# A four-layer transformer stack on one core: experts rewritten in turns, weights transferred one stage ahead, rotation moved to VectorE

## The chip, the cores and the metric

One core of one Trainium2 chip runs one program. The metric is the device time of that program in microseconds (us), median of several executions; one further execution was profiled. Every time below comes from that profiled execution unless it is called a median.

## The reference

The input is `x`, 16 sequences of 256 tokens of width 128. Four layers follow one another; each is adaLN-modulated attention and then an adaLN-modulated feed-forward part, with gates `ga`, `gb` from the condition `c`.

```
mod = (_silu(L_c) @ L_wmod).reshape(L_c.shape[0], 6, 1, -1)
sa, ca, ga, sb, cb, gb = (mod[:, 0], ..., mod[:, 5])
ga = (2 * (ga >= 0) - 1) * jnp.maximum(jnp.abs(ga), 0.25)     # gb likewise
x = x + ga * attention(_layernorm(x) * (1 + ca) + sa)
x = x + gb * ffn(_layernorm(x) * (1 + cb) + sb)
```

Two of the eight parts matter most here. The feed-forward part of layer 0 is a mixture of 8 experts, computed for all tokens, with the best 2 weighted:

```
gu = jnp.einsum('th,ehn->ten', flat, gate_up_proj) + gate_up_bias
gate = jnp.minimum(gu[..., :I], LIMIT)
up = jnp.clip(gu[..., I:], -LIMIT, LIMIT)
glu = gate * jax.nn.sigmoid(gate * ALPHA)
down = jnp.einsum('tei,eih->teh', (up + 1.0) * glu, down_proj) + down_bias
```

The feed-forward part of layer 2 is itself two rounds of windowed attention, with normalised and rotated queries and keys (`q * cos * scale + rotate_half(q) * sin * scale`), and a gated GELU perceptron.

## The kernel before

`x` stays in SBUF for the whole program. The program is a sequence of stages, and each stage is a block in which every engine walks its own list of instructions; a barrier stands between stages, and the semaphores of the finished stage are cleared there. The stages are: constants (`cst`), then for each layer a gates stage (`gates_phase`), an attention stage and a feed-forward stage. In the order of time they are `cst`, gates, `a0`, `f0` (the experts), gates, `a1`, `f1`, gates, `a2`, `w0`, `g0`, `w1`, `g1`, gates, `a3`, `f3`, store. `w` is the windowed attention of layer 2 and `g` its perceptron. Each stage goes over the 16 sequences, two token tiles of 128 each.

A gates stage has TensorE multiply one-hot matrices with the layer's gate rows (32 matmul instructions, line 192) so that each of 16 rows is repeated on all 128 partitions, and ScalarE and VectorE copy the eight banks out (lines 200 and 206). Each compute stage then loads its own weights over SyncE's queue (`load`, line 1320) and waits for them before the first normalisation.

Most stages run "in turns" (`all_turns`): a table in `ORDERS` lists the steps of one turn, and a step `(k, kind, ...)` belongs to the sequence that entered `k` turns ago, so that three or four sequences are in flight. Every engine filters the same list, so the table sets the order on each engine. The experts' stage `f0` is older: `walk` merges two lists, a front (normalisation, router, weights of the experts) and a back (eight experts, then the sum), by weights in `WEIGHTS["f0"]`; its loop takes two sequences in one pass. For each expert in `f0` before:

- TensorE makes four `gates`/`ups` products (256 columns each, line 2679) in two rings of two banks, and later four down products (line 2689).
- VectorE adds the bias to the gate half and cuts it at 7 (`f_gate`, line 2784, two instructions of 256 columns); ScalarE moves the up half out of PSUM with its bias (`f_up_raw`, line 2711, two instructions) and takes a tanh of the gate (line 2715).
- VectorE clamps the up half (`f_up`, line 2803) and makes `f_glu` (line 2807); GpSimd multiplies the two into `f_hidden` (line 2731); VectorE adds the weighted down product to `f_mixed` (line 2795, two instructions).

In a `w` stage, for each of two token tiles, VectorE sums squares (`w_total`, line 3139), GpSimd takes the power -0.5 (`w_inverse`, line 3086), VectorE normalises the keys (`w_raw`, line 3146), multiplies by the cosines (`w_by_cos`, line 3151), GpSimd multiplies by the sines in two halves (`w_by_sin`, line 3094), and VectorE adds both (line 3159, "rotate"). The transposed keys are copied out of PSUM by VectorE (`w_kT`, line 3165).

`PairAttention` (stages `a0` and `a3`) has VectorE clear the packed queries, the packed keys and the value tiles at its start (lines 967 to 976).

## Time and profile before

| | us |
|---|---|
| median of 3 executions | 4540.35 (4538.03 to 4540.85) |
| profiled execution, its own time | 4530.99 |
| its span | 4529.2 |
| `cst` to the start of `a0` (gates from 25.76) | 0 to 36.17 |
| `a0` | 36.17 to 1100.91 |
| `f0`, first instruction to last | 1104.06 to 1671.44 |
| `a1` (gates from 1673.96) | 1684.59 to 2399.02 |
| `f1` | 2401.63 to 2690.26 |
| `a2` (gates from 2693.49) | 2704.64 to 2877.27 |
| `w0`, `g0` | 2879.85 to 3259.65, 3262.64 to 3381.96 |
| `w1`, `g1` | 3384.36 to 3768.13, 3771.11 to 3901.17 |
| `a3` (gates from 3903.52) | 3913.82 to 4369.11 |
| `f3` | 4371.90 to 4517.77 |

Over the whole span TensorE is busy 79%, VectorE 70%, ScalarE 45% and GpSimd 16%. These are averages over stages that have different limits, so each stage is read by itself. A busy TensorE is not one at its peak: matmuls are pipelined, and their ends are modelled.

### The profile page before, as it was taken

How to read it: one execution, taken by the hardware profiler on the slowest of the kernel's cores; microseconds unless marked ns; L12 is line 12 of the kernel's file. 1: busy time of each engine (PE TensorE's matmuls, PEld its weight loads, DVE VectorE, ACT ScalarE, POOL GpSimd, SP SyncE). 2: the span in 40 equal slices, each digit the busy share in tenths (PEclk: the TensorE clock that was granted, in tenths of full speed). 3: DMA queues.
4: the chain of work that ended last, by engine and by line, in shares of the span. 5: the costliest groups of instructions: out<-in, count | busy, mean ns of one | idle time of the engine just before them, and what ended most of it. 6: DMA issues, size and time to landing. Idle time of an engine off the chain costs nothing. (4 is left out here: it accounts for less than half of the span.)

```text
span 4529.2 us, 98041 instructions
## 1 busy us (share of the span) xinstructions
PE 3590.2 (79%) x35493; PEld 2519.5 (56%) x35493; DVE 3180.6 (70%) x7416; ACT 2042.7 (45%) x4132; POOL 744.9 (16%) x580
## 2 busy tenths in 40 slices
PE   5899989997877768999994446699778996677776
PEld 3555555554666655766773335366565665444444
DVE  5777777774777765666666867688657885677767
ACT  2566666664333333444453323366416662244431
POOL 0000000000323220000000001365306660000000
PEclk7899999998989998999997768799899998788878
DMA  1000000001000000000000000000000000000000
GB/s 48 3 4 5 4 4 4 4 4 31 1 1 0 1 25 1 2 2 2 2 1 6 0 4 0 13 1 0 5 13 1 0 0 5 4 3 3 3 7 19
DMA packets 29284, 26.15 MB, mean 6 GB/s; under 512 B 14324, under 2 KB 24296, under 8 KB 28776
## 3 DMA queue, kind: packets, MB, share of 16 engines
q1 hardware_dynamic: 28904, 20.90, 1.6%
q8 instruction: 261, 4.28, 0.4%
q14 instruction: 119, 0.97, 0.1%
HBM read 16.82 MB, written 2.10 MB: 4 GB/s over the span
## 5 line engine op out<-in xcount | busy, mean ns | idle before, releaser
L1031 DVE TENSOR_REDUCE a_row_max<-a_to_dve_bank 128x4 f32<-128x1024 f32 (+1 forms) x512 | 625.4, 1222 | 162.7 <-PE a_to_dve_bank L825 148.1
L926 ACT ACTIVATE a_probs<-a_to_act_bank 128x1024 f32<-128x1024 f32 x512 | 515.6, 1024 | 351.7 <-PE a_to_act_bank L825 175.8
L881 PE MATMUL a_outs<-a_probs,a_v 128*32 128x128 f32 x8192 | 328.5, 288 | 1.6 <-ACT a_featured L935 0.9
L1594 ACT ACTIVATE a_probs<-a_scores_bank,a_shift 128x256 f32<-128x256 f32 (+1 forms) x512 | 210.9, 451 | 142.9 <-DVE a_shift L1651 141.5
L843 PE MATMUL a_to_dve_bank<-a_kT,a_qT 64*128 64x256 bf16 (+1 forms) x2560 | 217.2, 267 | 66.1 <-DVE a_row_max L1031 55.6
L276 POOL TENSOR_TENSOR a_rstd<-a_var,a_power 128x2 f32<-128x2 f32 x64 | 44.7, 699 | 1330.8 <-DVE a_var L250 1330.8
L881 PEld LDWEIGHTS a_outs<-a_probs,a_v 128*32 128x32 f32 x8192 | 206.3, 113 | 97.6 <-issue 64.6
L3057 ACT ACTIVATE w_probs<-w_scores_bank,w_shift,w_inverse 128x128 f32<-128x128 f32 x512 | 189.7, 470 | 152.7 <-DVE w_shift L3176 152.6
L1604 ACT COPY a_probsT<-a_turned_bank 128x512 f32<-128x512 f32 x192 | 116.4, 606 | 248.8 <-PE a_turned_bank L1518 248.8
L3094 POOL TENSOR_TENSOR w_by_sin<-w_raw,w_turned_tables 128x512 f32<-128x512 f32 x128 | 221.8, 1753 | 29.6 <-DVE w_raw L3146 29.6
L3086 POOL TENSOR_TENSOR w_inverse<-w_total,w_power 128x16 f32<-128x16 f32 x64 | 184.5, 2899 | 230.0 <-DVE w_total L3141 229.9
L862 PE MATMUL a_to_act_bank<-a_qT,a_kT 64*128 64x128 bf16 (+1 forms) x1792 | 209.4, 313 | 15.4 <-issue 11.0
L2731 POOL TENSOR_TENSOR f_hidden<-f_up,f_glu 128x512 f32<-128x512 f32 x128 | 162.1, 1267 | 256.5 <-DVE f_glu L2807 256.5
L2711 ACT ACTIVATE f_up_raw<-f_ups_bank,f_b_up 128x256 f32<-128x256 f32 x256 | 106.1, 465 | 184.6 <-PE f_ups_bank L2679 184.6
L2689 PE MATMUL f_downs_bank<-f_w_down,f_hidden 128*128 128x128 f32 x1024 | 150.7, 296 | 42.7 <-POOL f_hidden L2731 42.7
L945 POOL TENSOR_TENSOR a_packed_q<-a_rest_q,a_packed_q 128x512 bf16<-128x512 f32 (+1 forms) x64 | 50.6, 791 | 792.1 <-ACT a_packed_q L911 792.1
L843 PEld LDWEIGHTS a_to_dve_bank<-a_kT,a_qT 64*128 64x128 bf16 x2560 | 85.4, 98 | 169.0 <-DVE a_row_max L1031 104.5
L917 ACT COPY a_qT<-a_to_act_bank 128x2048 bf16<-128x2048 bf16 (+1 forms) x96 | 151.6, 1580 | 60.3 <-PE a_to_act_bank L773 60.0
L2689 PEld LDWEIGHTS f_downs_bank<-f_w_down,f_hidden 128*128 128x128 f32 x1024 | 139.4, 206 | 59.8 <-POOL f_hidden L2731 55.5
L2679 PE MATMUL f_gates_bank<-f_hT,f_w_in 128*128 128x256 f32 x512 | 154.4, 429 | 17.9 <-DVE f_gate L2784 17.9
L276 POOL TENSOR_TENSOR f_rstd<-f_var,f_power 128x2 f32<-128x2 f32 x48 | 34.7, 724 | 747.1 <-DVE f_var L250 747.1
L1633 DVE TENSOR_TENSOR a_qk<-a_proj_bank,a_qk_bias 128x512 f32<-128x512 f32 x128 | 88.3, 690 | 94.8 <-PE a_proj_bank L1494 94.6
(396 smaller groups left out, 8949.5 us busy)
## 6 DMA issues: line engine op xcount, KB each, us to landing
a_qT<-a_maxT SPq DMA_DIRECT2D x192, 8.0 KB
a_qT<-a_maxT SPq DMA_DIRECT2D x192, 2.0 KB
f_w_in<-in_L_gate_up SPq DMA_DIRECT2D x1, 2048.0 KB
out<-res_x SPq DMA_DIRECT2D x1, 2048.0 KB, 8.7
cst_wmod<-in_L_wmod SPq DMA_DIRECT2D x4, 384.0 KB, 4.5
a_w<-in_L_w SPq DMA_DIRECT2D x1, 1536.0 KB, 6.3
w_w<-in_L_wqkv SPq DMA_DIRECT2D x2, 768.0 KB, 4.3
g_w<-in_L_w SPq DMA_DIRECT2D x2, 341.0 KB
```

What stands on the lines that cost most here:

```text
L843: mm = pe.matmul(bank[:, c:c + w], self.qT[slot][r, row + u, qt * P:(qt + 1) * P], self.kT[slot][r, (row + u) // a.sets, 0:w], start=(u == ...
L862: mm = pe.matmul(out, self.kT[slot][r, head, keys], self.qT[slot][r, 4 * c + u:4 * c + u + units, queries], start=(u == 0), stop=True, ski ...
L881: mm = pe.matmul(self.outs[32 * u:32 * u + 32, col:col + P], self.v[slot][:, kb, 2 * head + half, :], self.probs[n % 4][:, half, u * P:(u ...
L926: to_act.emptied(self.nc.scalar.activation(self.probs[exps % 4][:, :, :].rearrange("p a q -> p (a q)"), bank[:, :], ACT.Exp, scale=self.a. ...
L1031: to_dve.emptied(dve.tensor_reduce(self.row_max[:, qt, :, row:row + units], bank[:, :].rearrange("p (a u k) -> p a u k", a=2, u=units), AX ...
L1594: ins = self.nc.scalar.activation(self.probs[n % 2][:, c, i * w:(i + 1) * w], bank[:, c * 512 + i * w:c * 512 + (i + 1) * w], ACT.Exp, bia ...
L2679: mm = pe.matmul(bank[:, c * TOK:(c + 1) * TOK], w_in[:, e, (first + c) * P:(first + c + 1) * P], h.hT[bo][:, :], start=(c == 0), stop=Tru ...
L2689: mm = pe.matmul(bank[:, t * P:(t + 1) * P], hidden[e % 4][:, c, t * P:(t + 1) * P], w_down[:, e * C + c, :], start=(t == 0 and c == 0), s ...
L2731: pool.tensor_tensor(hidden[e % 4][:, :, :], up[e % 4][:, :, :], glu[e % 4][:, :, :], ALU.mult).then_inc(hidden_ready, 1)
L3057: ins = self.nc.scalar.activation(self.probs[t][:, c, g, :], scored[:, at_bank:at_bank + P], ACT.Exp, bias=self.shift[:, t, c, g:g + 1], s ...
L3086: pool.tensor_tensor(self.inverse[slot][:, t, :, :].rearrange("p c h -> p (c h)"), self.total[slot][:, t, :, :].rearrange("p c h -> p (c h ...
L3094: last = pool.tensor_tensor(self.by_sin[t][:, :, :, here], self.raw[turn.slot(k, 2)][t][:, :, :, there], self.turned_tables[:, :, 1, t, he ...
```

## The change

**Transfers ahead.** A tile `arena` in two halves holds the weights. The even stages use one half, the odd stages the other, and each stage's SyncE issues the transfers of the next stage's weights (`load_ahead`) and waits for them before its end. The stages' own waits for their weights go. The sequences' middle results `y` of layer 2, three of `a0`'s `probs` tiles and `heads_outT` share the arena. Tables that had to be padded with zeros by VectorE come padded from memory.

**No gate stages.** The constants' stage no longer builds one-hot matrices. The first stage writes the gate rows and layer 1's modulation rows to DRAM, and reads them back repeated over the partitions; each later gate tile is transferred in the stage before its use. `a0` waits for the first gates only at its first `out` step. `f1` finds its rows in the arena and has no row matmuls and no eight ScalarE copies.

**Experts in turns.** `f0` becomes the class `ExpertsFfn` with its own table `ORDERS["f0"]`, three sequences deep. ScalarE takes the gate half out of PSUM as `short = relu(7 - gate)`, then a sigmoid instead of a tanh; VectorE multiplies (`lit`, `hidden`), and GpSimd makes only the `rstd`. The router's weights come from a sigmoid and three more small VectorE instructions in each sequence.

**Rotation on VectorE.** In `w`, the products with the sines move from GpSimd to VectorE, and the copy of the transposed keys from VectorE to ScalarE; the table of `w` is a new one. In `a0` and `a3` the clearing of packed queries and value tiles moves from VectorE to GpSimd.

```diff
+ARENA = (5280, 6320)
...
+def load_ahead(sp, ahead, pairs):
+
+    load(sp, ahead, pairs)
+    if pairs:
+        sp.wait_ge(ahead, 16 * len(pairs))
...
-def gates_phase(nc, layer, res):
...
+        gates = {1: (1, 0), 2: (1, 1), 3: (2, 0), 4: (2, 1), 5: (3, 0), 9: (3, 1)}
+        constants_phase(nc, dram, res, weights[0].pairs)
+        for n, (layer, _, run) in enumerate(stages):
             res["mod"] = res["mods"][layer]
-            attention(nc, dram, res)
-            ffn(nc, dram, res)
+            coming = list(weights[n + 1].pairs) if n + 1 < len(stages) else []
+            if n in gates:
+                coming.append(gate_pair(res, *gates[n]))
+            run(weights[n], coming)
...
+            if a.name == "a0":
+                sp.dma_start(res["gate_dram"].rearrange("l g (b d) -> b l g d", b=BATCH),
+                             res["gate_rows"][0:BATCH, :, :].rearrange("b l (g d) -> b l g d", g=2)).then_inc(written, 16)
+                sp.dma_start(res["mod_dram"].rearrange("(b n) -> b n", b=BATCH),
+                             res["mod_rows"][0:BATCH, 0, :, :].rearrange("b n d -> b (n d)")).then_inc(written, 16)
+                sp.wait_ge(written, 2 * 16)
+                load(sp, at.gates_ready, [gate_pair(res, 0, g) for g in range(2)])
+            load(sp, ahead, coming)
...
+            elif kind == "gate":
+                e, = at
+                bank = gates.take(act)
+                shorted[e] = gates.empty()
+
+                self.deep(act, self.hidden_ready, turn, k, e)
+                for c in range(self.C):
+                    ins = self.nc.scalar.activation(self.short[e % self.DEEP][:, c, :], bank[:, c * TOK:(c + 1) * TOK], ACT.Relu,
+                                                    bias=self.below[:, e, c:c + 1], scale=-1.0)
+                gates.emptied(ins)
...
+            elif kind == "sigmoid":
+                e, = at
+                act.wait_ge(self.gates.free, shorted[e])
+                self.nc.scalar.activation(self.sig[e % self.DEEP][:, :, :], self.short[e % self.DEEP][:, :, :], ACT.Sigmoid,
+                                          bias=self.sig_bias[:, 0:1], scale=-self.ALPHA).then_inc(self.sig_ready, 1)
...
+            elif kind == "lit":
+                e, = at
+                dve.wait_ge(self.clamped, self.nth(turn, k, e))
+                dve.wait_ge(self.sig_ready, self.nth(turn, k, e))
+                dve.tensor_tensor(self.lit[e % DEEP][:, :, :], self.sig[e % DEEP][:, :, :], self.raised[e % DEEP][:, :, :],
+                                  ALU.mult).then_inc(self.lit_ready, 1)
+            elif kind == "hidden":
+                e, = at
+                dve.wait_ge(self.lit_ready, self.nth(turn, k, e))
+                self.deep(dve, self.downs.full, turn, k, e)
+
+                dve.scalar_tensor_tensor(out=self.hidden[e % DEEP][:, :, :], in0=self.short[e % DEEP][:, :, :], scalar=self.LIMIT,
+                                         in1=self.lit[e % DEEP][:, :, :], op0=ALU.subtract, op1=ALU.mult).then_inc(self.hidden_ready, 1)
...
-            elif kind == "sin":
-                t, = at
-                pool.wait_ge(self.unit_ready, self.nth(turn, k, t))
-                self.past(pool, self.rotated_ready, turn, k, 1, QT, t + 1)
-                for half in range(2):
-                    here, there = slice(H * half, H * half + H), slice(H - H * half, 2 * H - H * half)
-                    last = pool.tensor_tensor(self.by_sin[t][:, :, :, here], self.raw[turn.slot(k, 2)][t][:, :, :, there],
...
+            elif kind == "sin":
+                t, = at
+                dve.wait_ge(self.unit_ready, self.nth(turn, k, t))
+                for half in range(2):
+                    here, there = slice(H * half, H * half + H), slice(H - H * half, 2 * H - H * half)
+                    last = dve.tensor_tensor(self.by_sin[t][:, :, :, here], self.raw[slot][t][:, :, :, there],
```

How the change moves instructions is shown at three places. First VectorE in the experts' stage, in the part behind the loop, before. `f0_gate1` is the buffer of expert 1 and of expert 5 (four buffers each), and a row reads line, operation, output from inputs, columns, and how often it stands in a row.

```order
L2795 SCALAR_TENSOR_TENSOR f0_mixed1<-f0_downs_bank1,f0_half_weight1,f0_mixed1 128x128 x2
L2784 TENSOR_SCALAR f0_gate1<-f0_gates_bank1,f0_b_in 128x256 x2
L2803 TENSOR_SCALAR f0_up0<-f0_up_raw0 128x512
L2807 SCALAR_TENSOR_TENSOR f0_glu0<-f0_tanh0,f0_gate0 128x512
L2795 SCALAR_TENSOR_TENSOR f0_mixed1<-f0_downs_bank0,f0_half_weight1,f0_mixed1 128x128 x2
L2784 TENSOR_SCALAR f0_gate2<-f0_gates_bank0,f0_b_in 128x256 x2
```

The same engine and stage now, in the turn ahead of the loop:

```order
L2878 SCALAR_TENSOR_TENSOR f0_hidden3<-f0_short3,f0_lit3 128x512
L2871 TENSOR_TENSOR f0_lit0<-f0_sig0,f0_raised0 128x512
L2865 TENSOR_SCALAR f0_raised1<-f0_up_raw1 128x512
L2878 SCALAR_TENSOR_TENSOR f0_hidden0<-f0_short0,f0_lit0 128x512
L2871 TENSOR_TENSOR f0_lit1<-f0_sig1,f0_raised1 128x512
L2886 SCALAR_TENSOR_TENSOR f0_mixed1<-f0_downs_bank0,f0_minus_weight1,f0_mixed1 128x128 x2
L2865 TENSOR_SCALAR f0_raised2<-f0_up_raw2 128x512
```

VectorE no longer empties the gate banks, and has the product `hidden` in its own list in place of GpSimd's; it no longer keeps one fixed distance between the steps of an expert.

Second, ScalarE in the same stage. Before, behind one sequence's router step:

```order
L2715 ACTIVATE f0_tanh3<-f0_gate3 128x512
L2711 ACTIVATE f0_up_raw0<-f0_ups_bank0,f0_b_up 128x256 x2
L2715 ACTIVATE f0_tanh0<-f0_gate0 128x512
L2711 ACTIVATE f0_up_raw1<-f0_ups_bank1,f0_b_up 128x256 x2
L2715 ACTIVATE f0_tanh1<-f0_gate1 128x512
```

Now:

```order
L2771 ACTIVATE f0_short1<-f0_gates_bank1,f0_below 128x256 x2
L2763 ACTIVATE f0_odds<-f0_lowered 128x16
L2785 ACTIVATE f0_sig0<-f0_short0,f0_sig_bias 128x512
L2779 ACTIVATE f0_up_raw1<-f0_ups_bank1,f0_b_up 128x256 x2
L2771 ACTIVATE f0_short2<-f0_gates_bank0,f0_below 128x256 x2
L2779 ACTIVATE f0_up_raw2<-f0_ups_bank0,f0_b_up 128x256 x2
L2785 ACTIVATE f0_sig1<-f0_short1,f0_sig_bias 128x512
```

Both halves of an expert's PSUM output are now emptied by ScalarE, four instructions of 256 columns instead of two.

Third, VectorE in the first window stage, at the rotation of one tile. Before (GpSimd's sines are not in VectorE's list):

```order
L3146 TENSOR_TENSOR w0_raw00<-w0_raw00,w0_inverse0 128x512
L3146 TENSOR_TENSOR w0_raw01<-w0_raw01,w0_inverse0 128x512
L3151 TENSOR_TENSOR w0_by_cos0<-w0_raw00,w0_turned_tables 128x1024
L3159 TENSOR_TENSOR w0_by_cos0<-w0_by_cos0,w0_by_sin0 128x1024
```

Now:

```order
L3283 TENSOR_TENSOR w0_heads_out0<-w0_outs_bank0,w0_share 128x2x4x64
L3254 TENSOR_TENSOR w0_by_sin1<-w0_raw11,w0_turned_tables 128x16x32 x2
L3246 TENSOR_TENSOR w0_by_cos1<-w0_raw11,w0_turned_tables 128x1024
L3262 TENSOR_TENSOR w0_by_cos1<-w0_by_cos1,w0_by_sin1 128x1024
L3288 COPY w0_heads_outT<-w0_misc_bank0 128x512
```

Two products of 512 columns now stand ahead of each product with the cosines on VectorE, and its copies to `w_kT` are gone.

## Rows read from the trace of the kernel before

**Rows 1.** Busy time by stage: `f0`, `a1`, `w0` (window, us, then each engine).
```profile
1118.00:1671.00 553.00, 432.34 (x2240) 363.76 (x2240) 417.38 (x1248) 180.62 (x400) 173.25 (x144) 0.91 0.00 1
1694.00:2399.00 705.00, 648.92 (x6496) 483.67 (x6496) 425.72 (x880) 316.36 (x1216) 11.13 (x16) 0.95 0.01 2
2888.00:3260.00 372.00, 325.29 (x2752) 222.71 (x2752) 294.87 (x416) 232.55 (x528) 209.20 (x112) 0.97 0.00 0
```
**Rows 2.** Timeline from the experts through the gates to `a1`.
```profile
1673.96 8.55 PEld L192 LDWEIGHTS gt_rows<-res_gate_rows,res_one_hot 128*128 128x128 f32 x32 [4.36 <-issue]
...
1684.59 0.06 DVE L234 MEMSET a_idle<- 128x2 f32 x1 [0.94 <-PEq L66]
...
1694.34 0.49 DVE L243 BATCH_NORM_STATS2 a_stats<-res_x 128x6 f32<-128x128 f32 x2 [9.66 <-DMA a_bias<-in_L_wo_bias]
```
**Rows 3.** Timeline: VectorE's first wait for weights in `f0`, `f1`, `a2`, `w0`, `g0`, `f3`.
```profile
1117.98 0.18 DVE L2743 TENSOR_SCALAR f_b_up<-f_b_in 128x16 f32<-128x16 f32 x1 [13.49 <-DMA f_b_down<-in_L_down_bias]
...
2407.82 0.55 DVE L2024 TENSOR_REDUCE f_qw_top<-f_raw_gate 128x24 f32<-128x384 f32 x1 [4.82 <-DMA f_raw_down<-in_L_ffn_w_down]
...
2709.36 0.49 DVE L243 BATCH_NORM_STATS2 a_stats<-res_x 128x6 f32<-128x128 f32 x2 [4.57 <-DMA a_bias<-in_L_wo_bias]
...
2886.11 0.23 DVE L3113 SCALAR_TENSOR_TENSOR w_turned_tables<-w_tables,w_scales 128x64 f32<-128x64 f32 x1 [5.55 <-DMA w_tables<-in_c_rotary]
...
3267.50 0.23 DVE L3375 COPY g_upper<-res_y 128x128 f32<-128x128 f32 x1 [4.15 <-DMA g_affine<-in_L_affine]
...
4376.22 0.49 DVE L243 BATCH_NORM_STATS2 f_stats<-res_x 128x6 f32<-128x128 f32 x2 [3.87 <-DMA f_route_scale<-in_L_ffn_route_scale]
```
**Rows 4.** Timeline in `a0`: GpSimd's first `rstd`, SyncE's first transfers of `maxT`.
```profile
46.05 0.69 POOL L276 TENSOR_TENSOR a_rstd<-a_var,a_power 128x2 f32<-128x2 f32 x1 [45.61 <-DVE a_var L250]
...
101.94 4.52 SPq L959 DMA_DIRECT2D a_qT<-a_maxT  x6
```
**Rows 5.** Groups by line in the experts' stage (busy us, mean ns, idle before).
```profile
L2784 DVE TENSOR_SCALAR f_gate<-f_gates_bank,f_b_in 128x256 f32<-128x256 f32 x256 | 111.6, 478 | 31.4 <-issue 22.3 <-PE f_gates_bank L2679 5.0 <-DVE f_weightT L2773 0.9
L2807 DVE SCALAR_TENSOR_TENSOR f_glu<-f_tanh,f_gate 128x512 f32<-128x512 f32 x128 | 87.5, 684 | 0.0
L2795 DVE SCALAR_TENSOR_TENSOR f_mixed<-f_downs_bank,f_half_weight,f_mixed 128x128 f32<-128x128 f32 x256 | 77.5, 344 | 40.8 <-PE f_downs_bank L2689 39.7
...
L2689 PE MATMUL f_downs_bank<-f_w_down,f_hidden 128*128 128x128 f32 x1024 | 150.7, 296 | 42.7 <-POOL f_hidden L2731 42.7
...
L2711 ACT ACTIVATE f_up_raw<-f_ups_bank,f_b_up 128x256 f32<-128x256 f32 x256 | 106.1, 465 | 184.6 <-PE f_ups_bank L2679 184.6
L2715 ACT ACTIVATE f_tanh<-f_gate 128x512 f32<-128x512 f32 x128 | 80.6, 630 | 146.8 <-DVEq L2788 146.6
```
**Rows 6.** Timeline of `f0`: TensorE's last product of a pass, VectorE's first instruction of the next.
```profile
1407.36 1.03 PE L2679 MATMUL f_ups_bank<-f_hT,f_w_in 128*128 128x256 f32 x4
1410.38 0.88 DVE L2784 TENSOR_SCALAR f_gate<-f_gates_bank,f_b_in 128x256 f32<-128x256 f32 x2 [3.69 <-issue]
```
**Rows 7.** Groups by line in `w0`.
```profile
L3159 DVE TENSOR_TENSOR w_by_cos<-w_by_cos,w_by_sin 128x1024 f32<-128x1024 f32 x32 | 51.5, 1609 | 0.6
L3146 DVE TENSOR_TENSOR w_raw<-w_raw,w_inverse 128x512 f32<-128x512 f32 x32 | 29.6, 925 | 2.6 <-POOL w_inverse L3086 2.0 <-DVE res_y L3196 0.2
L3165 DVE COPY w_kT<-w_misc_bank 128x512 f32<-128x512 f32 x32 | 21.8, 681 | 1.1 <-PE w_misc_bank L2946 1.0
```
**Rows 8.** Timeline of one turn of `w0`: GpSimd's power and sines, VectorE beside them.
```profile
2999.71 5.76 POOL L3086 TENSOR_TENSOR w_inverse<-w_total,w_power 128x16 f32<-128x16 f32 x2 [7.28 <-DVE w_total L3141]
...
3005.12 0.69 DVE L3146 TENSOR_TENSOR w_raw<-w_raw,w_inverse 128x512 f32<-128x512 f32 x1
...
3009.03 4.40 POOL L3094 TENSOR_TENSOR w_by_sin<-w_raw,w_turned_tables 128x512 f32<-128x512 f32 x2 [0.63 <-DVE w_raw L3146]
...
3010.32 1.98 DVE L3159 TENSOR_TENSOR w_by_cos<-w_by_cos,w_by_sin 128x1024 f32<-128x1024 f32 x1
...
3016.80 1.22 DVE L3159 TENSOR_TENSOR w_by_cos<-w_by_cos,w_by_sin 128x1024 f32<-128x1024 f32 x1
```

810 lines of the change are left out of this document (418 added, 392 removed).

## The prediction, made before the result was known

> **What bounds the kernel now.** I read the busy times by stage first, since the change touches some stages only [rows 1]. In the experts' stage `f0` no engine is full: of 553 us TensorE is busy 432 (78%), VectorE 417 (75%), ScalarE 181, GpSimd 173. So order and waits set its time. The groups by line name the waits: TensorE stands 42.7 us ahead of the down products until GpSimd has made `f_hidden`, VectorE 40.8 us ahead of `f_mixed` until those products are there, and VectorE 22.3 us ahead of `f_gate` for nothing that the trace shows [rows 5]. The timeline places the last: at the end of a pass of the loop VectorE and TensorE have both run dry, and VectorE's next instruction comes 3.69 us later [rows 6]. In the window stage TensorE is busy 325 of 372 us (87%), VectorE 295, ScalarE 233 and GpSimd 209; it runs in turns, and its slack is small. Then I read the timeline at the borders of stages. A gates stage lies bare in the path: its first weight load is at 1673.96, `a1` begins at 1684.59, and `a1`'s first real instruction comes only at 1694.34, after 9.66 us of waiting for weights [rows 2]. Six more stages begin with such a wait [rows 3].
>
> **The borders.** Each gates stage goes: 10.6 us by 1684.59 minus 1673.96 [rows 2], four times, 42.5. The barrier ahead of it stays, now ahead of the next stage. The waits for weights go: 9.66 [rows 2], and 13.49, 4.82, 4.57, 5.55, 4.15 and 3.87 [rows 3], where `w` and `g` come twice, so 55.8. `f1` gains some 1 us more, since eight copies on ScalarE stood ahead of its first quantising, and its memsets go with `g`'s; the new `f0` has two more small instructions at its start, 0.18 each by the like of them [rows 3]. Together 100. The transfers themselves must hide: the largest set, 3 MB for `f0`, took 13.5 us with nothing beside it, and it now goes during `a0`, whose 1064 us are cover enough; what else SyncE does there, the `maxT` transfers, is queued behind it and comes first at 101.94, some 65 us after the start at 36.17 [rows 4]. Without that cover the 55.8 would be back. For `a0` itself 0.6 MB follow `x` in the constants' stage, whose end VectorE sets; I cost it at nothing, at most 3 us.
>
> The clearing that moves to GpSimd in `a0` and `a3`: `a0`'s first `rstd` ran at 46.05, 9.9 us after the stage's start [rows 4]. GpSimd's own speed at clearing is not in the trace; below by nothing gained (its list is serial, and `rstd` stands behind the clearing), above by 7 of the 9.9 us, since the keys' clearing and the normalisation stay ahead. I take 2 for both stages. Borders: -102, between -92 and -107.
>
> **The experts.** TensorE's work stays: 432 us as booked, 27.0 a sequence; its weight loads give 364, 22.7 a sequence [rows 1], and the true need lies between. VectorE loses `f_gate`, 111.6, and gains `hidden`, 128 instructions of 512 columns like `f_glu`, 87.5; `f_glu`'s place is taken by `lit`, the same size; 3 small ones in each of 16 sequences at 0.18 add 8.6 [rows 3, 5]. That makes 417.4 - 111.6 + 87.5 + 8.6 = 402, or 25.1 a sequence. ScalarE gets two more instructions for each expert at 0.465, and the sigmoid for the tanh at 0.63: 2.49 an expert, 19.9 a sequence [rows 5]. GpSimd has almost nothing left. So VectorE (25.1) and TensorE (22.7 to 27.0) are nearly level. What goes is GpSimd's link in the chain and the fixed distance of steps; with three sequences in flight the pass no longer ends with every engine dry.
>
> How near can a stage in turns come to its busiest engine? `a1` has TensorE busy in 649 of 705 (92%), `w0` has VectorE busy in 79% of its time beside a TensorE at 87% [rows 1]. At 92% `f0` would last 402/0.92 = 437, at 79% 509; I take the middle of 86.5%, 464. Against 553 that is -89, between -116 and -44. ScalarE is at 69% in this, and it now must free both rings' banks; TensorE's product for expert e+2 is queued behind that, and this is the new wait that I expect to see.
>
> **The window stages.** VectorE gains the sines: 64 instructions of 512 columns in a stage, priced by `w_kT` and the short form of `w_raw` at 0.69, or 44. It loses `w_kT`, 21.8 [rows 7]. And its own instructions beside GpSimd's sines get shorter: the rotate beside a `w_by_sin` took 1.98 us, alone 1.22 [rows 8]; at a mean of 1.609 the 32 of them carry 32 x 0.39 = 12.5 us of it, and `w_raw` at 0.925 against 0.69 another 7.5 [rows 7, 8]. Some 2 us sit on the cosines. Sum: 44 - 21.8 - 22 = 0. VectorE stays at 295; ScalarE goes to 255 of 372. The latency of the sines falls from 4.40 us (two halves, beside VectorE) to 1.4, and this is the gain: I take 8 us a stage of its 372, between 20 (to 93% TensorE, as `a1`) and a loss of 8 (all of VectorE's added 22 us not fully given back). Twice: -16, from -40 to +16.
>
> The Trainium skill weighs on this. Its page "SBUF — State Buffer", section "SBUF: two separate sides", has VectorE and GpSimd share a port pair as an exclusive lock for a whole instruction, taken by VectorE instructions with two SBUF inputs. The 1.98 against 1.22 agrees. The same rule speaks against the change, because GpSimd keeps the power, and the sines are now VectorE instructions with two SBUF inputs beside it; what the trace shows of that is a rival, below.
>
> **Sum.** -102 - 89 - 16 = -207. The profiled execution took 4530.99, so the new one 4324; the median of the runs lies 9.4 above that execution, so 4333 in the medians' terms. The likeliest case's own range is 4300 to 4368.
>
> **The rivals.**
>
> - *The experts gain half.* ScalarE's bank frees and VectorE's list alternate, and `f0` keeps about the share of today, 75 to 79%: 402/0.75 = 536 to 509. For: two engines level, rings of two banks, an order that couples them. The total is then 4378 to 4405. Chance 0.20.
> - *All gains more.* `f0` at 92% and `w` at -20 each: 4333 - 27 - 24 = 4282. For: `a1` does it. Against: it has one engine well ahead of the others. 0.12.
> - *VectorE becomes the window's bound.* If GpSimd's power (5.76 us for two) disturbs VectorE as the sines did, the 22 us don't come back in either stage, and with no latency gain it is 4333 + 16 + 44 = 4393. Against: `w_raw` at 3005.12 ran 0.69 while the power ran until 3005.47 [rows 8]. 0.08.
> - *The transfers don't do what is said.* Waits stay because the transfers end late, or are moved to the ends of stages: 55.8 back, 4389. Against: stages of 119 us and more, transfers of at most 13.5. 0.05.
> - *Slower: ScalarE and VectorE take turns for each expert.* If with four buffers and two banks nothing overlapped between them, an expert would cost 2.49 + 402/128 = 5.63 us, `f0` 721, and the total 4530.99 - 118 + 168 + 9.4 = 4590. It decides from 5.2 us an expert (553 + 118 = 671 over 128). Against: the order puts the gate half of expert 2 ahead of the sigmoid of expert 1, so it is written to overlap. 0.03.
> - *The lock.* If every one of the 64 powers held up a two-input VectorE instruction for its whole 2.88 us [rows 8], that would add 184, and the total would be 4517. The row at 3005.12 speaks against it. 0.02. By the section named above the loser waits until the other has ended; on this power the trace does not agree.
>
> **How the numbers follow.** The forecast has 0.50. Low end: all bounds at their best would be 4540.35 - 107 - 116 - 40 = 4277, and the second rival is at 4282; I put it at 4285, so a tenth may lie below. High end: 4415, above the first, third and fourth rivals. Outside lie the two slow ones and parts of the others, under 0.2. A measurement of this kernel tells about 0.2% (9 us) from no change. Faster 0.96, same 0.01, slower 0.03.
>
> **What would show each step.** No instruction of gates stages, and `a1`, `a2`, `a3` beginning some 3 us after the last instruction of the stage before; the first normalisation within 1 us of a stage's start. `f0` from first to last near 465 us, VectorE near 400 busy in it, the largest wait TensorE for a bank. The down products' wait for `hidden` at most a few us. In `w` each rotate at 1.22 us, the power alone on GpSimd, 364 us from first turn to last instead of 372. I would be wrong if the experts' stage were above 509 or below 437, if `w` came out slower, or if some SyncE wait stood at a border.

## The result, and the profile after

The changed kernel takes **4242.84 us** (median of 4 runs, 4235.2 to 4243.5) against 4540.6 beside it: a ratio of 0.9341, 95% interval 0.9325 to 0.9357. The direction was right. The size was not: 298 us were gained where 207 had been forecast, and the time lies 42 us below the low end of the range. The profiled execution took 4243.5 us; its span, from its first instruction to its last, is 4241.6.

Busy time by stage in the changed kernel: `f0`, `a1`, `w0`, `a3` (window, its length, then PE, PEld, DVE, ACT and POOL with their instructions, the granted clock, the DMA share and GB/s). The first three rows answer to [rows 1].

```profile
1083.66:1485.20 401.54, 376.05 (x2240) 332.13 (x2240) 367.70 (x1168) 276.69 (x657) 14.06 (x16) 0.98 0.03 10
1490.05:2192.67 702.62, 647.48 (x6496) 481.69 (x6496) 424.15 (x872) 317.94 (x1217) 10.45 (x15) 0.95 0.02 6
2650.44:3012.13 361.69, 319.56 (x3008) 211.84 (x3008) 291.52 (x463) 247.13 (x560) 100.93 (x48) 0.96 0.02 5
3626.18:4086.32 460.14, 343.86 (x4512) 208.58 (x4512) 337.77 (x855) 202.26 (x257) 28.78 (x56) 0.79 0.03 6
```

`f0` is where the surprise is: 401.5 us instead of 553 (464 had been forecast), VectorE busy 368 (forecast 402) and at 92% of the stage, TensorE busy 376 of its 401.5 for the same 2240 products that took it 432 before, at a mean granted clock of 0.98 of full speed instead of 0.91.

Groups by line of the changed kernel in `f0`, VectorE's and TensorE's (busy us, mean ns, idle before and its releasers); they answer to [rows 5].

```profile
L2742 PE MATMUL f_downs_bank<-res_arena,f_hidden 128*128 128x128 f32 x1024 | 137.0, 279 | 10.1 <-DVE f_hidden L2878 10.1
...
L2779 ACT ACTIVATE f_up_raw<-f_ups_bank,f_b_up 128x256 f32<-128x256 f32 x256 | 109.4, 492 | 79.3 <-PE f_ups_bank L2733 79.3
...
L2878 DVE SCALAR_TENSOR_TENSOR f_hidden<-f_short,f_lit 128x512 f32<-128x512 f32 x128 | 87.4, 683 | 1.2
L2871 DVE TENSOR_TENSOR f_lit<-f_sig,f_raised 128x512 f32<-128x512 f32 x128 | 86.5, 686 | 4.8 <-ACT f_sig L2785 3.4 <-DVE f_chosen L2836 0.3
...
L2865 DVE TENSOR_SCALAR f_raised<-f_up_raw 128x512 f32<-128x512 f32 x128 | 53.9, 421 | 7.2 <-ACT f_up_raw L2779 6.2
```

The down products wait 10.1 us for their hidden tile, where it was 42.7 [rows 5]. VectorE waits for almost nothing. TensorE has no wait for a bank, which had been forecast as the largest: ScalarE waits for TensorE's products (79.3 us), not the other way round. The clamp runs in 0.421 us; beside GpSimd's products it had taken 0.527.

The border from `f0` to `a1` in the changed kernel, a timeline (start, duration, engine, line, operation, in brackets the idle time before); it answers to [rows 2].

```profile
1484.30 0.42 DVE L2626 TENSOR_TENSOR res_x<-res_x,f_scratch 128x256 f32<-128x256 f32 x1
1487.16 0.38 SPq L1312 DMA_DIRECT2D res_arena<-in_L_ffn_w_gate  x1
1487.24 0.06 DVE L204 MEMSET a_idle<- 128x2 f32 x1 [2.52 <-PEq L69]
...
1487.55 0.49 DVE L213 BATCH_NORM_STATS2 a_stats<-res_x 128x6 f32<-128x128 f32 x2 [0.22 <-issue]
```

2.8 us lie between VectorE's last addition and the first statistics, where it had been 23 [rows 2]; `f1`'s weights are being asked for meanwhile. No compute engine waits for a transfer at a border. From the last instruction of a stage to the first of the next that is no clearing (in `a0` and `a3` to the first `rstd`), the ten borders and the start of `a0` add up to 69.5 us instead of 173.5: **104 us gained, 102 forecast**.

### The profile page after: what moved, and what is told of

Same layout as the page of the kernel before. It is cut to its first block and busy times, and to the rows that moved or that the text cites. A ratio compares the mean times of both kernels' runs of the same rounds, so it can differ in the third digit from the quotient of the medians.

```text
span 4241.6 us, 98937 instructions
## 1 busy us (share of the span) xinstructions
PE 3464.4 (82%) x35845; PEld 2417.8 (57%) x35845; DVE 3104.5 (73%) x7365; ACT 2156.4 (51%) x4430; POOL 382.2 (9%) x340
## 5 line engine op out<-in xcount | busy, mean ns | idle before, releaser
L912 ACT ACTIVATE res_arena<-a_to_act_bank 128x1024 f32<-128x1024 f32 x384 | 385.5, 1024 | 271.3 <-PE a_to_act_bank L810 130.7
L866 PE MATMUL a_outs<-res_arena,a_v 128*32 128x128 f32 x6144 | 252.4, 291 | 1.2 <-ACT a_featured L921 0.9
L1670 ACT COPY a_probsT<-a_turned_bank 128x512 f32<-128x512 f32 x192 | 116.6, 607 | 246.0 <-PE a_turned_bank L1584 245.9
L866 PEld LDWEIGHTS a_outs<-res_arena,a_v 128*32 128x32 f32 x6144 | 156.3, 114 | 83.9 <-issue 60.1
L912 ACT ACTIVATE a_probs<-a_to_act_bank 128x1024 f32<-128x1024 f32 x128 | 131.2, 1025 | 78.2 <-PE a_to_act_bank L847 38.3
L810 PE MATMUL a_to_dve_bank<-res_paired 64*128 64x256 bf16 (+2 forms) x1536 | 154.1, 280 | 0.0
L1560 PE MATMUL a_proj_bank<-a_hT,res_arena 128*128 128x256 f32 x512 | 145.8, 410 | 6.7 <-DVE a_qk L1699 5.5
L2779 ACT ACTIVATE f_up_raw<-f_ups_bank,f_b_up 128x256 f32<-128x256 f32 x256 | 109.4, 492 | 79.3 <-PE f_ups_bank L2733 79.3
L921 ACT COPY a_featured<-a_outs 128x512 f32<-128x512 f32 x160 | 94.0, 588 | 107.9 <-PE a_outs L866 107.9
L1715 DVE TENSOR_REDUCE a_row_max<-a_scores_bank 128x4 f32<-128x1024 f32 (+1 forms) x96 | 117.2, 1221 | 38.6 <-PE a_scores_bank L1627 37.8
L2742 PE MATMUL f_downs_bank<-res_arena,f_hidden 128*128 128x128 f32 x1024 | 137.0, 279 | 10.1 <-DVE f_hidden L2878 10.1
L3029 PE MATMUL w_proj_bank<-res_arena,w_hT 128*128 128x512 f32 x256 | 137.6, 648 | 8.7 <-DVE w_hT L2939 8.7
```

Source lines behind the costliest of these rows:

```text
L810: mm = pe.matmul(out, self.res["half_ident"][r, n, :], self.res["half_masks"][r, 2 * which + n:2 * which + n + 1, cols].broadcast_to([64, ...
L866: mm = pe.matmul(self.outs[32 * u:32 * u + 32, col:col + P], self.v[slot][:, kb, 2 * head + half, :], self.probs[n % 4][:, half, u * P:(u ...
L912: to_act.emptied(self.nc.scalar.activation(self.probs[exps % 4][:, :, :].rearrange("p a q -> p (a q)"), bank[:, :], ACT.Exp, scale=self.a. ...
L1560: mm = pe.matmul(bank[:, i * TOK:(i + 1) * TOK], self.w[:, n * P:(n + 1) * P], self.hT[:, :], start=(i == 0), stop=True, skip_group_check= ...
L3029: proj.filled(pe.matmul(bank[:, :], self.hT[slot][:, self.SPANS[t]], self.w[:, c * self.INNER:(c + 1) * self.INNER], start=True, stop=True))
```

## The experiments

The ratio of each is against the kernel before, measured beside it. Stage times are from the first statistics of `f0` to its last addition, and for the window stages from the first `turned_tables` to the end. In the diffs `+` is the experiment's.

**The theory that I started from:** the order in turns (three sequences in flight) made the gain in `f0` (A). Its rivals: taking GpSimd out of the chain made it (B); both carry a part (C). None had the gate's move to ScalarE as the cause. "Own time" is the time of the one execution that was profiled.

**Second profiles of both kernels.** No edit.

> The changed kernel itself once more, for a second profile. If its stages repeat, the experts' stage lasts 401 us again (within 2), the last attention body (from its first normalised tile to the end of the stage) 455 us (within 1), and the own time is 4243 (within 9). If the 7 us by which that last attention was longer than before belong to one execution and not to the kernel, it comes out nearer to 448.

Measured: `f0` 401.6, the body of `a3` from its first normalised tile 455.9 (455.4 in the first profile), own time 4244.43. All of it repeats.

> The kernel before once more, for a second profile. The attention body of layer 3 lasted 455 us in its first profile and 460.1 and 460.6 in two of the changed kernel, but 453.6 to 457.7 in three variants that don't touch it. If that is scatter of executions, it may come out anywhere from 453 to 461 here. The body of layer 0 (1064 us from its first to its last instruction, against 1053 to 1056 with the change) should stay at 1064 if its 8 us belong to the kernels.

Measured: own time 4533.77. Counted from the first normalised tile, so without the clearing that the change moved, layer 3's attention `a3` lasted 448.3 and 446.5 us in before's two profiles, 455.4 and 455.9 in the changed kernel's, and 447.9 to 455.6 in the variants that leave its steps alone. Two profiles of one kernel agree within 2 us, so the spread goes with the kernel and not with the execution, and edits in other stages move it as much as the whole change did. One thing differs in the DMA records of `a3`: one of the two queues that bring instructions has 6 packets in both profiles of before and 21 and 22 in the changed kernel; the three variants with 7 to 9 last 447.9 to 449.4, those with 20 to 23 last 448.6 to 455.6. That these packets are the cause is not shown. Layer 0's attention `a0`, counted the same way, lasted 1054.1 and 1055.7 before and 1043.3 to 1047.0 in every kernel with the change, so its 8 us belong to the kernels. Before's `f0` lasted 564 here against 554, at a granted clock of 0.88 against 0.91; so that stage alone carries 10 us of scatter before.

**The cube of `f0`.** Three parts, each as in the changed kernel or undone: the order, the engine of the hidden tile, the engine of the gate half. The diffs are cut at `...`. Where GpSimd makes the hidden tile and ScalarE the gate half, the subtraction of 7 is left out, so the output differs; where VectorE reads the gate half, it stores the clamped gate itself, and the hidden tile is a plain product.

```diff
 (f0_pool_hidden)
+            elif kind == "hidden":
+                pool.wait_ge(self.lit_ready, self.nth(turn, k, e))
+                pool.tensor_tensor(self.hidden[e % self.DEEP][:, :, :], self.short[e % self.DEEP][:, :, :],
+                                   self.lit[e % self.DEEP][:, :, :], ALU.mult).then_inc(self.hidden_ready, 1)
...
 (f0_plain)
-    DEPTH, UNROLL = 3, 2
+    DEPTH, UNROLL = 2, 2
...
-        return ORDERS["f0"]
...
+        return [({"front": 0, "back": 1}[half], name, *at)
+                for half, kind, *at in merged(front, old + [("finish",)], WEIGHTS["f0"]) for name in parts.get(kind, [kind])]
 (f0_vector_gate)
-                    ins = self.nc.scalar.activation(self.short[e % self.DEEP][:, c, :], bank[:, c * TOK:(c + 1) * TOK], ACT.Relu,
-                                                    bias=self.below[:, e, c:c + 1], scale=-1.0)
...
+                    ins = dve.tensor_scalar(self.short[e % DEEP][:, c, :], bank[:, c * TOK:(c + 1) * TOK], self.b_in[:, e, c:c + 1],
+                                            self.LIMIT, ALU.add, ALU.min)
```

> One part undone: in the experts' stage GpSimd makes the hidden tile again (a product of two tiles; the subtraction of 7 is left out, so the output differs), with the order in turns kept. Theory A, the order in turns made the gain: the stage stays at 401 to 425 us, since VectorE has 87 us less to do and three sequences in flight hide a longer link; total 4243 to 4267. Theory B, taking GpSimd out of the chain made the gain: 500 us or more, total 4342 or more, with TensorE waiting for hidden tiles again. Theory C, both carry a part: between 425 and 500. In all of them the clamp on VectorE (0.42 us) goes back towards 0.53 us.

> The other part undone: the experts' stage keeps its new work on each engine, and takes back the order of before (two sequences in flight, each expert's steps at fixed distances, one sequence's front merged in by weights). Theory A: 500 us or more, total 4342 or more, with a hole at the end of each pass again and TensorE waiting for hidden tiles. Theory B: at most 430 us, total at most 4272. Theory C: between 430 and 500 us.

> Both parts undone (again without the subtraction of 7); of the change in the experts' stage only the gate on ScalarE, the sigmoid and its small instructions are left. Theories A and B both say some 530 to 560 us, as before's 553, total 4372 to 4402. If it is below 500 us, the move of the gate half from VectorE to ScalarE (112 us off VectorE) carried the gain, which neither has as its main cause.

> The experts' stage alone: VectorE reads and clamps the gate half again (as before), ScalarE loses it, the order in turns and the hidden tile on VectorE stay. VectorE's list goes from 367 to some 367 + 112 = 479 us busy. If the stage follows VectorE's list, it lasts 500 to 520 us (92 to 96 % busy), total 4342 to 4362. If ScalarE's part in the chain were what counts, and VectorE had room, it would stay below 440 us.

> The experts' stage alone: both VectorE's gate half and GpSimd's hidden tile as before, only the order in turns (and the sigmoid with its small instructions) left of the change. If the order alone carries little, 520 to 553 us, total 4362 to 4395. If the order carries the 87 us that undoing it cost with the new work on each engine, 466 us, total 4308. VectorE's list is 417 plus 9 us of small instructions, and GpSimd's 172 us beside it stretch it.

> The experts' stage with order and gate half of before, but the hidden tile on VectorE: the corner in which VectorE has every product. VectorE is busy 465 us with this list in the order in turns, where the stage took 501 (93 %). If the order's worth is what it was with the gate on ScalarE (96 us between 402 and 498), the stage is near 600, total 4440; if the longer list fills the holes of the plain order, it is at 500 to 550 us, total 4340 to 4390.

> The experts' stage with order, gate half and hidden tile all as before; what is left of the change there is the sigmoid in place of the tanh, with its small instructions, and weights that are there when it starts. If nothing but these three parts carries the gain, the stage comes back to what two profiles of the kernel before showed, 554 and 564 us, total 4393 to 4405, so that the order in turns alone is worth some 75 us at the old assignment (it took 482 there). If it stays below 530 us, something else of the new code carries 25 us or more.

| order | gate | hidden | `f0`, us | total, us | ratio (95%) |
|---|---|---|---|---|---|
| turns | ScalarE | VectorE | 401.5 | 4242.84 | 0.9341 (0.9325-0.9357) |
| turns | ScalarE | GpSimd | 442.6 | 4277.81 | 0.9423 (0.9407-0.9438) |
| turns | VectorE | VectorE | 500.8 | 4338.14 | 0.9556 (0.9540-0.9572) |
| turns | VectorE | GpSimd | 481.6 | 4320.81 | 0.9515 (0.9499-0.9530) |
| before's | ScalarE | VectorE | 497.8 | 4330.30 | 0.9534 (0.9516-0.9551) |
| before's | ScalarE | GpSimd | 472.0 | 4310.99 | 0.9498 (0.9482-0.9514) |
| before's | VectorE | VectorE | 584.9 | 4418.00 | 0.9736 (0.9717-0.9755) |
| before's | VectorE | GpSimd | 570.2 | 4409.54 | 0.9719 (0.9701-0.9737) |

With all undone the stage is back at before's 554 to 564 and a little above, so these three parts carry the gain. The first two runs by themselves met C's ranges (442.6 and 497.8 us); what refutes it as a full account, with A and B, is the third, at 472 where A and B had 530 to 560. Each leaves out the gate. Its move to ScalarE is worth 98.2 us from before's corner (570.2 to 472.0) and 99.3 in the changed one (500.8 to 401.5), 87.1 and 39.0 in the other two places. The order is worth 96.3 in the changed assignment (497.8 to 401.5), 88.6 in before's, 84.1 with every product on VectorE, but only 29.4 with the gate on ScalarE and the hidden tile on GpSimd. So gate and order weigh about the same. Of the expectations for single corners, the one that VectorE's list sets the stage held in `f0_vector_gate` (500.8); 481.6 with GpSimd's product there fell between both that had been offered. And the hidden tile's move to VectorE **loses** 15 to 26 us in three of its four places (14.7, 25.8, 19.2) and gains (41.1 us) only once the order and the gate have moved. The parts are worth nothing like a sum.

Where GpSimd makes the hidden tile in the order in turns, VectorE's rows show it (`f0_pool_hidden`, groups by line in `f0`):

```profile
L2800 POOL TENSOR_TENSOR f_hidden<-f_short,f_lit 128x512 f32<-128x512 f32 x128 | 175.7, 1377 | 235.4 <-DVE f_lit L2878 208.0 <-PE f_downs_bank L2742 27.4
...
L2878 DVE TENSOR_TENSOR f_lit<-f_sig,f_raised 128x512 f32<-128x512 f32 x128 | 116.6, 921 | 15.4 <-issue 10.3 <-ACT f_sig L2785 1.2
...
L2871 DVE TENSOR_SCALAR f_raised<-f_up_raw 128x512 f32<-128x512 f32 x128 | 77.1, 602 | 25.2 <-ACT f_up_raw L2779 25.1
```

87.4 us of work leave VectorE, and 53.3 come back: `lit` 116.6 instead of 86.5, the clamp 77.1 instead of 53.9. It is busy 364.7 us, nearly the 367.7 with the product on it, and waits 25.1 us for `up_raw` and 10.3 for nothing shown besides. So a product on GpSimd relieved VectorE of next to nothing here. The two means hide two kinds of instruction, as a timeline of this run shows:

```profile
1201.94 0.42 DVE L2871 TENSOR_SCALAR f_raised<-f_up_raw 128x512 f32<-128x512 f32 x1
1202.10 1.38 POOL L2800 TENSOR_TENSOR f_hidden<-f_short,f_lit 128x512 f32<-128x512 f32 x1 [3.15 <-DVE f_lit L2878]
1202.40 1.64 DVE L2878 TENSOR_TENSOR f_lit<-f_sig,f_raised 128x512 f32<-128x512 f32 x1
```

The `lit` that starts 0.3 us after GpSimd's product lasts 1.64 us and ends behind it; the clamp that had started before it is not slowed. The 32 `lit` that start while such a product runs are the long ones, all but one about 1.6 us; the other 96 last 0.69.

The busy rows of three corners (`f0_plain`, `f0_all_undone`, `f0_vector_gate`; one window each):

```profile
1081.79:1579.58 497.79, 420.82 (x2240) 367.41 (x2240) 395.38 (x1168) 279.36 (x657) 11.13 (x16) 0.88 0.02 8
```
```profile
1083.98:1654.20 570.22, 455.41 (x2240) 386.02 (x2240) 428.63 (x1296) 180.76 (x401) 173.48 (x144) 0.85 0.02 7
```
```profile
1083.63:1584.40 500.77, 405.19 (x2240) 347.91 (x2240) 465.37 (x1424) 178.01 (x401) 14.04 (x16) 0.94 0.02 8
```

In `f0_vector_gate` VectorE is busy 465 of 501 us, 93%, and 10 of the other 35 are the hole that follows below. The same 2240 products keep TensorE "busy" for 376 us at a clock of 0.98, 405 at 0.94, 421 at 0.88, 455 at 0.85. Before's two profiles have 432 at 0.91 and 448 at 0.88, so the clock is not all of it. TensorE's busy time is no constant of the work: where it runs dry more often, these rows show a lower clock and longer products too.

**A hole at the end of a pass, and the packets in it.** Before has VectorE stand 3.69 us at the end of each pass [rows 6], which I had put down to engines that have run dry with two sequences in flight. `f0_plain` has before's order with two sequences and no such hole. What goes with it is another thing, read from the DMA view of one stretch of `f0` (1150 to 1450 us; queue, kind, packets, MB, share). Before, `f0_all_undone` and `f0_plain`:

```profile
q14 instruction: 21, 0.17, 0.2%
```
```profile
q14 instruction: 21, 0.17, 0.2%
q8 instruction: 2, 0.03, 0.0%
```
```profile
q8 instruction: 1, 0.02, 0.0%
q14 instruction: 1, 0.01, 0.0%
```

Queue q14 goes with VectorE's hole, q8 with TensorE's in `a1` below. Where the hole is, instructions are being brought in all through the stage; where it isn't, they are not. They also lie in the hole itself: in that of [rows 6], from 1406.69 to 1410.38, two packets of 8 KB run from 1407.4 to 1408.6, and each of before's other five holes has such a pair, each of the six of `f0_all_undone` one. The hole is there in before, `f0_all_undone`, `f0_plain_vector_gate` and (at 2.1 us a pass) `f0_vector_gate`, and absent in the other five corners. All that have it have the gate on VectorE, which makes VectorE's program of a pass longer; `f0_vector_gate_pool_hidden` has the gate there too and no hole. So 19 of the 98 us that the gate's move is worth from before's corner are this hole (six passes of `f0_all_undone`), and 10 of the 99 in the changed setting. That the engine stands because its instructions are not there yet is the likely cause; the trace names no releaser.

**What sets `f0` now.**

```diff
 (f0_scalar_clamp2: BY_SCALAR = (3, 7); f0_scalar_clamp4: (1, 3, 5, 7))
...
-                dve.tensor_scalar(self.raised[e % DEEP][:, :, :], self.up_raw[e % DEEP][:, :, :], 1.0 - self.LIMIT, 1.0 + self.LIMIT,
-                                  ALU.max, ALU.min).then_inc(self.clamped, 1)
+                self.nc.scalar.activation(self.raised[e % self.DEEP][:, :, :], self.up_raw[e % self.DEEP][:, :, :], ACT.Relu,
+                                          bias=self.fourteen[:, 0:1], scale=-1.0).then_inc(self.clamped_act, 1)
...
 (f0_half_down)
-                    for c in range(C):
-                        mm = pe.matmul(bank[:, t * P:(t + 1) * P], self.hidden[e % self.DEEP][:, c, t * P:(t + 1) * P],
+                    mm = pe.matmul(bank[:, t * P:(t + 1) * P], self.hidden[e % self.DEEP][:, 0, t * P:(t + 1) * P],
...
```

ScalarE makes the two-sided clamp as two one-sided ones, the first while it empties the bank (not shown here), and `lit` takes the constant back out.

> A version that goes on from the changed kernel. VectorE is busy 92 % of the experts' stage and ScalarE 69 %, so for two of eight experts the up half's clamp goes to ScalarE, as two one-sided ones (the first while it empties the bank, the second 128x512 at about 0.7 us by its sigmoid). VectorE loses 32 x 0.42 = 13.5 us, ScalarE gains 24. If VectorE's list sets the stage, it gets 10 to 14 us shorter, total 4229 to 4233. If the chain through ScalarE does, it stays within 3 us or gets longer.

> The same for four of eight experts. VectorE loses 27 us, ScalarE gains some 48 and is busy about 325 us. If VectorE's list sets the stage: 20 to 27 us shorter, total 4216 to 4223. If ScalarE's in-order list then delays the emptying of banks (it stands behind the clamp), TensorE waits for it and the stage is no shorter than 395 us, total 4238 or more.

> The changed kernel with half of the down products left out in the experts' stage (only the first 128 of an expert's 256 hidden columns are used, so the output differs; 512 instead of 1024 products, everything else stays). TensorE loses about 68 of its 376 busy us. If TensorE's list sets the stage now (busy 94 %), the stage gets shorter by 15 us or more, until VectorE's 368 us are 95 % of it: 385 us, total 4227 or less. If VectorE and the order of steps set it, it stays within 5 us of 401.5, total 4238 to 4248.

Measured: 398.7 us with two clamps moved (total 4238.55, ratio 0.9342, 0.9325 to 0.9359), 405.3 with four (also 4238.55, 0.9340, 0.9322 to 0.9357), 396.4 with half of the down products. Neither total is told from the changed kernel's. The rows of `f0_scalar_clamp2` in `f0`, and of `f0_half_down` in `f0` and in `a1`:

```profile
1085.70:1484.36 398.66, 375.59 (x2240) 332.12 (x2240) 358.83 (x1136) 299.76 (x689) 14.07 (x16) 0.98 0.03 10
```
```profile
1085.66:1482.03 396.37, 330.15 (x1728) 273.47 (x1728) 366.24 (x1168) 278.21 (x657) 14.02 (x16) 0.97 0.03 10
1486.87:2166.49 679.62, 638.15 (x6496) 476.45 (x6496) 423.95 (x872) 317.47 (x1217) 10.43 (x15) 0.97 0.01 5
```

VectorE's list 9 us shorter buys 3, 19 us shorter buys nothing; TensorE's 46 us shorter buys 5. With four clamps moved, VectorE waits 25.3 us for `up_raw` from ScalarE, which is busy 322 of 405. So no one list sets the stage. That VectorE (92%) and TensorE (94%) each take over where the other gives way is the likely reading; a kernel with both lists shorter was not tried.

The total of `f0_half_down` is 4215.23 (0.9287, 0.9273 to 0.9302), 28 us less, and only 5 of that lie in `f0`. The other 23 lie in `a1`, whose code is untouched. The waits of TensorE in the middle 500 us of `a1` (longest groups: us, times, longest), first in the changed kernel, then in `f0_half_down`, each with the packets that bring instructions in the same stretch:

```profile
PE a_scores_bank L1622 <- issue: 18.3, 5, 3.9
PE a_misc_bank L1551 <- DVE a_xhat L225: 6.7, 8, 0.9
...
q8 instruction: 52, 0.85, 0.8%
```
```profile
PE a_misc_bank L1551 <- DVE a_xhat L225: 11.7, 13, 1.1
...
q8 instruction: 8, 0.13, 0.1%
```

`a1` has the same hole as `f0` had: 3.4 to 3.9 us at the end of each pass (3.0 to 3.3 in before), with instructions fetched again, before and after the change alike. In `f0_half_down`, whose TensorE program ahead of `a1` is shorter, it is gone. The holes make 18.3 of the 23 us; the rest is not accounted for. The output differs there, so data differ too; that `f0_pool_hidden`, whose data also differ, has `a1` at 702.9 speaks for the program and not the data. What decides it (length, or where the loop lies) was not tried.

**The window stages.** Theory S: the sines on VectorE make the gain; O: the order; V: the split of the values' products (the changed kernel makes those of the first 128 queries as two products of 64 columns, before as one of 128).

```diff
 (w_pool_sines)
...
-                    last = dve.tensor_tensor(self.by_sin[t][:, :, :, here], self.raw[slot][t][:, :, :, there],
+                    last = pool.tensor_tensor(self.by_sin[t][:, :, :, here], self.raw[turn.slot(k, 2)][t][:, :, :, there],
...
 (w_old_order: the list ORDERS["w"] of before)
-        (0, "tokens"), (1, "pow", 0), (0, "hT"), (2, "scores", 0), (0, "shift"), (3, "outT", 1), (0, "qk", 0, 0),
+        (0, "tokens"), (0, "hT"), (2, "scores", 0), (0, "shift"), (1, "pow", 0), (1, "unit", 0), (2, "max", 0),
...
 (w_whole_values)
-            for here, n in ((slice(0, P // 2), (0, 2)[t]), (slice(P // 2, P), t)):
+            for here, queries, keys in self.BLOCKS[t]:
...
```

> The window stages alone: GpSimd makes the sine products again, all else as in the changed kernel, its order too. Theory S, the sines on VectorE make the window stages' gain: each goes from 362 us to 375 or more, total 4269 or more; each rotate goes from 1.23 us back to about 1.6. Theory O, the new order makes it: up to 366 us each, total up to 4251. Theory V, the second half of the values' products makes it: as O here.

> The window stages alone: the order of steps of before, with the new work on each engine. Theory S: at most 366 us each, total at most 4251. Theory O: 373 us or more each, total 4265 or more. Theory V: as S here.

> The window stages alone: the values' products of the first 128 queries are again one product of 128 columns of probabilities, not two of 64 (768 products a stage instead of 1024). By the two profiles TensorE was busy 51.8 us in the 768 and is 41.9 us in the 1024. Theory V: the window stages get longer by 5 to 12 us each, total 4253 to 4267. Theories S and O: within 3 us each, total 4237 to 4249, as TensorE has slack.

Measured: 364.3 and 369.2 us with the sines on GpSimd, total 4241.23 (0.9339, 0.9324 to 0.9355), no different; 374.7 and 376.2 with the old order, total 4270.15 (0.9404, 0.9388 to 0.9419); 363.2 and 366.1 with whole products, total 4246.47 (0.9350, 0.9333 to 0.9368), not told from no change. Busy rows of `w_pool_sines`, then of `w_old_order`, for `w0` and `w1`:

```profile
2650.60:3014.85 364.25, 317.87 (x3008) 211.09 (x3008) 266.90 (x399) 246.58 (x560) 193.68 (x112) 0.97 0.02 5
3133.40:3502.59 369.19, 323.80 (x3008) 214.77 (x3008) 267.02 (x399) 248.48 (x561) 193.74 (x112) 0.95 0.01 2
```
```profile
2654.80:3029.54 374.74, 320.60 (x3008) 210.16 (x3008) 288.89 (x463) 248.55 (x560) 100.30 (x48) 0.97 0.01 5
3148.30:3524.52 376.22, 323.50 (x3008) 211.67 (x3008) 288.99 (x463) 249.94 (x561) 100.59 (x48) 0.96 0.01 2
```

S falls: in the new order the engine of the sines makes 2.6 and 6.6 us of a stage (the second a little over the 366 us that O had allowed), which the total does not show, and in before's order none (373.5 before, 374.7 with the new assignment). O holds: 13 and 14 us a stage. V's 5 to 12 us did not come: 1.5 and 3.5. GpSimd's sines still cost VectorE something there (in `w_pool_sines` the product with the cosines takes 1.58 us instead of 1.22, and it waits 25.3 us for them), but VectorE has that room.

**The transfers taken out of the stages.**

```diff
 (weights_bare)
-            coming = list(weights[n + 1].pairs) if n + 1 < len(stages) else []
-            run(weights[n], coming)
+            if n:
+                load_phase(nc, n, weights[n].pairs + ([gate_pair(res, *gates[n - 1])] if n - 1 in gates else []))
+            run(weights[n], [])
```

> The transfers taken out of the preceding stages: each stage's weights and gates come in a small stage of their own ahead of it, with nothing beside them; all else as in the changed kernel. By the waits of before (13.49, 9.66, 4.82, 4.57, 5.55, 4.15, 3.87, with two of them twice) and some 3 us for each of the ten added borders: 56 + 30 = 86 us longer, 4329; between 4300 and 4345. If the hidden transfers slow the stages that they run beside, the bodies of the stages get shorter by what they cost; I expect no body to change by more than 2 us. The 8 us that the first attention body has gained stay, if they are not the transfers' doing.

Measured: 4330.37 (0.9542, 0.9526 to 0.9558), 87.5 more. Its waits for transfers, SyncE's, with their totals and times:

```profile
SPq L1324 <- DMA res_gate<-gates: 45.8, 6, 10.5
...
SPq L1324 <- DMA res_arena<-in_c_rotary: 3.9, 1, 3.9
SPq L1324 <- DMA res_arena<-in_L_down_bias: 3.9, 1, 3.9
```

The borders grow by 100 us and the bodies shrink by 14, of which 7.5 are `a3`'s (inside the spread above) and no other is above 2. So hidden transfers cost next to nothing beside the work. Laid bare, the gates' tile, 1 MB and asked for last, is what SyncE waits for six times, 10.5 us at the longest.

**The clearing on GpSimd.**

```diff
 (clear_f32)
-            pool.memset(self.packed_q[t][:, :, :, :], 0.0)
+            pool.memset(self.packed_q[t][:, :, :, :].bitcast(F32), 0.0)
```

> The clearing on GpSimd of the two packed tiles (128x4096 in bf16, 6.96 us for both) written as 128x2048 in fp32 of the same bytes. If its time goes by elements, it takes 3.5 us, and the first normalisation of the stage comes up to 3 us sooner after the stage's start than 9.2 us; if by bytes, nothing changes. The total moves by at most 4 us, which one look can't tell.

The start of `a0` in the changed kernel, GpSimd and one row of VectorE, and the clearing in `clear_f32`:

```profile
24.00 6.96 POOL L936 MEMSET a_packed_q<- 128x4096 bf16 x2 [23.56 <-POOLq L69]
...
33.19 0.70 POOL L246 TENSOR_TENSOR a_rstd<-a_var,a_power 128x2 f32<-128x2 f32 x1
```
```profile
26.98 6.14 DVE L220 TENSOR_SCALAR a_var<-a_mv 128x2 f32<-128x2 f32 x1
```
```profile
25.88 3.54 POOL L936 MEMSET a_packed_q<- 128x2048 f32 x2 [25.43 <-POOLq L69]
...
31.61 0.69 POOL L246 TENSOR_TENSOR a_rstd<-a_var,a_power 128x2 f32<-128x2 f32 x1
```

GpSimd's clearing goes by elements: 3.54 instead of 6.96 us for the same bytes, and the first `rstd` comes 5.7 us after the stage's start instead of 9.2. VectorE had cleared the same bytes in before as two times 128x2048 words, 1.76 us each. The kernel's one execution took 4240.17, which is not told from 4242.84.

**The version that the runs point to**, two clamps on ScalarE and this clearing:

> The version that the runs point to: two of eight clamps on ScalarE (the experts' stage took 398.7 instead of 401.5 us) and the packed tiles cleared as fp32 (3.54 instead of 6.96 us, first normalisation 3.5 us sooner in the first attention; 1 us in the last). Sum -3 - 3.5 - 1: some 7 us, 4235 to 4237, against the kernel before a ratio of 0.9335. If these pieces are lost elsewhere it stays at 4243; either way it is near what can be told apart.

Measured, median of 5 runs: **4234.81 us** (4231.7 to 4238.3), ratio 0.9330 (0.9317 to 0.9343). It was as expected, 8 us below the changed kernel's 4242.84, but the two intervals overlap and the two kernels were not measured beside each other: likely a little faster, not shown.

## Why the prediction was wrong, step by step

- **Borders, -102.** Right: -104 by the two traces. Its parts hold (gates stages gone, each wait for weights gone, transfers hidden). The clearing gave 0.7 us in `a0`, where GpSimd's 9 us took the place of VectorE's, and 2.3 in `a3`, 3.0 where 2 had been taken; the constants' stage, costed at nothing, gave 1.8 more.
- **Experts, -89: this step failed.** The stage went to 401.5, not 464, a miss of 63 us of the total's 90. The forecast was 402 us of VectorE work at a share of 86.5%, and both factors were off. *The 402*: it is 368. I took the durations of before's rows, with GpSimd beside them: the clamp's 0.527 (0.421 alone, 13.5 us over the stage) and `f_lowered`'s 0.504 (0.175 alone, 5 us). Another 11 us lie in the gate: I took off the group's busy time, 111.6, but its 256 instructions of 0.478 overlap and last 122.3 together. The last 5 us are closer overlap: VectorE's durations in `f0` add up to 477 us for 418 busy before and to 432 for 368 now, so a list is worth 0.85 to 0.88 of its sum. *The share*: 92%, not the middle between `a1` and `w0`. I even had the right row (`a1`) and took the middle, on the ground that two level engines would hinder each other; `f0` runs at 92% and 94% of both. At 368/0.92 the stage is 400.
- **The reason given for it** also failed in two places. "With three sequences in flight the pass no longer ends with every engine dry": the hole goes with the instruction packets, and `f0_plain` lost it with two sequences in flight. "The new wait is TensorE for a bank": there is none. What is right is that the gate's move to ScalarE, which I costed only as 111.6 us off VectorE's list, is with the order the largest part (98 to 99 us; the order 88.6 to 96.3 at the same two corners), and that GpSimd's link had to go, although by itself that loses.
- **TensorE's 432.** I said that its true need lay between 364 and 432; it was 376. The booked busy time of the same products ran from 376 to 455 us over the corners, so 432 bounded nothing.
- **Window stages, -16.** It was -26 (11.9 and 14.5). The mechanism was wrong: VectorE's account came out as forecast (291.5 against 295, the rotate at 1.228 us against 1.22), and this had no effect; the order, which I had not costed, made all of it. The rule on the lock that I held against the powers beside the sines had little to bite on: only 2 of 64 sine products start within a power. But in `w0` 15 normalisations of the keys (`w_raw`, two inputs in SBUF) do, and last 0.693 us against 0.688 for the others. So the trace does not agree with the Trainium skill ("SBUF — State Buffer", section "SBUF: two separate sides") for this power, as [rows 8] had said.
- **Layer 0's attention, nothing.** It was -8.3, and I had no term for it. The time sits at the pass ends: the three sequences at which the loop turns take 64 to 66 us instead of 68, the others 61.5 before and after. By the hole above I suspect instruction fetch again; but the packets that bring instructions are about as many before and now (165 and 167), so it is not shown.
- **Layer 3's attention, nothing.** Its body was 7.2 us longer, as above, and I had no term for that either. The two nearly cancel, which is luck.
- **The 9.4 us** between the profiled execution of before and its median were carried over to the new kernel. Before's second profile was below the median of the runs beside it too (4533.77 against 4541.31), but the changed kernel has no such offset (4243.5 and 4244.43 against 4242.84). Medians differ by 298, the profiled executions by 287.5. Why is open.
- Of the rivals, "all gains more" (4282) was the nearest, and it stopped at the same 437 us for `f0`: its bound was made from the same 402.
